# Attention layer on eight cores: two-step turns on TensorE, position corrections beside the projection, output weights prepared earlier

**Profiler page.** How to read it: one execution, slowest core, us unless ns; L and a number is a source line. 1 busy time by engine, 2 the same in 40 slices (tenths; PEclk the granted TensorE clock), 3 DMA queues, 4 the chain that set the end, 5 groups by cost and what they waited for, 6 DMA issues and landing times.

```text
span 1890.2 us, 32646 instructions; the slowest of 8 cores (1883.2 to 1890.2 us)
## 1 busy us (share of the span) xinstructions
PE 1777.9 (94%) x11150; PEld 706.3 (37%) x11314; DVE 1132.0 (60%) x1223; ACT 1226.7 (65%) x1329; POOL 130.7 (7%) x137
## 2 busy tenths in 40 slices
PE   4799999999999999999999999999996887999997
PEld 2344443333333333333333333333332232444443
DVE  5454425757576575657657476675756786544544
ACT  3122238888888998889889888988886992111111
POOL 1000101100100110010011001001000000000000
PEclk9899999999999999999999999999997998999999
DMA  6233233123112311411321131131113334313111
GB/s 195 78 101 108 82 84 88 49 36 91 63 46 47 97 57 28 104 48 49 69 72 60 28 102 45 52 71 57 63 28 98 123 84 166 101 52 105 67 45 45
DMA packets 178306, 141.03 MB, mean 75 GB/s; under 512 B 114208, under 2 KB 155296, under 8 KB 178144
## 3 DMA queue, kind: packets, MB, share of 16 engines
q1 hardware_dynamic: 161424, 79.38, 17.1%
q0 software_dynamic: 16000, 58.86, 8.2%
q10 hardware_dynamic: 720, 0.69, 0.1%
HBM read 79.98 MB, written 58.85 MB: 73 GB/s over the span
## 4 chain that ended last, share of the span: by engine, by line
PE 87%; SPq 4%; issue 4%; DMA 2%; DVE 2%; ACT 2%; ACTq 0%; DVEq 0%; POOL 0%; POOLq 0%
PE av L563 22%; PE sc L521 18%; PE fp L475 18%; PE sc L454 9%; PE sc L653 9%; PE fp L672 5%; SPq L352 2%; PE fp L497 2%; SPq L360 2%; PE av L446 2%; PE sc L537 1%; PE sc L544 1%; ACT tb L1067 1%; DMA ws<-wot 1%; DMA tb<-bavd 1%
## 5 line engine op out<-in xcount | busy, mean ns | idle before, releaser
L879 DVE TENSOR_TENSOR ac<-ac,tb 128x1024 f32<-128x1024 f32 x480 | 577.6, 1244 | 360.8 <-ACT tb L1073 360.2
L1067 ACT ACTIVATE tb<-sc,cst 128x1024 f32<-128x1024 f32 x512 | 545.6, 1117 | 148.6 <-PE sc L521 69.5
L1073 ACT ACTIVATE tb<-tb 128x1024 f32<-128x1024 f32 x512 | 513.7, 1061 | 0.0
L563 PE MATMUL av<-tb,vb 128*64 128x512 f32 x2048 | 502.4, 611 | 6.1 <-ACT tb L1073 5.0
L521 PE MATMUL sc<-qb,kb 64*128 64x512 bf16 (+8 forms) x3792 | 401.5, 341 | 27.9 <-ACT tb L1067 27.4
L475 PE MATMUL fp<-xnt,wh 128*128 128x512 bf16 x1419 | 346.3, 381 | 20.6 <-issue 17.6
L521 PEld LDWEIGHTS sc<-qb,kb 64*128 64x128 bf16 x3792 | 151.2, 95 | 347.2 <-issue 246.7
L563 PEld LDWEIGHTS av<-tb,vb 128*64 128x64 f32 x2048 | 125.5, 137 | 251.7 <-issue 249.8
L475 PEld LDWEIGHTS fp<-xnt,wh 128*128 128x128 bf16 x1536 | 132.1, 98 | 201.0 <-issue 70.7
L653 PE MATMUL sc<-xnt,kb 128*128 128x512 bf16 x752 | 168.7, 382 | 1.1 <-issue 0.3
L454 PE MATMUL sc<-kb,xnt 128*128 128x512 bf16 x497 | 132.9, 384 | 2.4 <-ACT xnt L994 1.5
(11 more groups left out here) (87 smaller groups left out, 1008.2 us busy)
## 6 DMA issues: line engine op xcount, KB each, us to landing
banddram<-pt POOLq DMA_DIRECT2D x32, 1024.0 KB, 5.0
bl<-banddram SPq DMA_DIRECT2D x576, 32.0 KB, 2.5
tb<-x SPq DMA_DIRECT2D x32, 512.0 KB, 3.5
cl<-banddram SPq DMA_DIRECT2D x576, 2.0 KB, 1.9
ws<-wat SPq DMA_DIRECT2D x16, 512.0 KB, 8.1
vb<-vdram SPq DMA_DIRECT2D x8, 1024.0 KB, 6.2
ws<-wft SPq DMA_DIRECT2D x16, 512.0 KB, 3.6
out<-vb POOLq DMA_DIRECT2D x16, 512.0 KB, 2.9
```

What stands on the lines that cost most here:

```text
L563: mm = e.matmul(AV[hh * 64:hh * 64 + 64, b * 512:b * 512 + 512], VB[:, vo:vo + 64], TB[:, to:to + 512], start=(c == 0), stop=(c == 15), ti ...
L879: e.tensor_tensor(acc, acc, tt, ALU.add).then_inc(v_add, 1)
L1067: e.activation(out=TB[:, to:to + 1024], in_=SC[g % 2][:, 0:1024], func=AF.Relu, bias=cc(SNB), scale=1.0).then_inc(a_re, 1)
L1073: e.activation(out=TB[:, to:to + 1024], in_=TB[:, to:to + 1024], func=AF.Square).then_inc(a_t, 1)
```

**Starting point.**

| what | before |
|---|---|
| median time of 3 runs | 1889.67 us (1889.51 to 2071.48) |
| the profiled execution | time 1891.74 us, span 1890.2 us (slowest core; others 1883.2 to 1890.2) |
| TensorE busy | 1777.9 us, 94% |
| ScalarE busy | 1226.7 us, 65% |
| VectorE busy | 1132.0 us, 60% |
| clip of one block, 128x1024, ScalarE | 1117 ns, x512 |
| square of one block, 128x1024, ScalarE | 1061 ns, x512 |
| first scores of the last pair | at 1407.5 us |
| last scores of the last pair | at 1560.4 us |
| first matmul of the output projection | at 1582.55 us |

**Task.**

```python
def _layernorm(x, axis=-1, eps=1e-5):
    m = jnp.mean(x, axis=axis, keepdims=True)
    v = jnp.var(x, axis=axis, keepdims=True)
    return (x - m) / jnp.sqrt(v + eps)
...
        qkv = (iQ @ Wa.T + ba).reshape(b, s, 3, H, AD)
        q = qkv[:, :, 0].transpose(0, 2, 1, 3)
        k = qkv[:, :, 1].transpose(0, 2, 1, 3)
        v = qkv[:, :, 2].transpose(0, 2, 1, 3)
        scores = jnp.einsum('bhqd,bhkd->bhqk', q, k)
        pos = jnp.arange(s)
        rp = jnp.clip(pos[None, :] - pos[:, None], -K_REL, K_REL) + K_REL
        r = rel_emb[rp]
        scores = scores + jnp.einsum('bhqd,qkd->bhqk', q, r)
        scores = scores / jnp.sqrt(jnp.asarray(AD, scores.dtype))
        t = jax.nn.relu(scores + sn_bias)
        t = t * t
        attn = t / (t.sum(-1, keepdims=True) + EPS)
        ctx = jnp.einsum('bhqk,bhkd->bhqd', attn, v)
        ctx = ctx.transpose(0, 2, 1, 3).reshape(b, s, H * AD)
        return ctx @ Wo.T + bo
...
        w_ternary = ste_quantize(weight)
        scale = jnp.maximum(jnp.mean(jnp.abs(weight)), EPS)
        return jnp.einsum('bsi,oi->bso', x, w_ternary * scale)
...
    x = x + _L0_attn_ref(_layernorm(x, axis=-1), ...)
    x = x + _L0_ffn_ref(_layernorm(x, axis=-1), L0_ffn_weight)
```

**Change tried.**

- The steps of a pair run on TensorE in turns of two: scores and differences of step s, twelve projection matmuls, scores and differences of step s+1, then four contexts (of steps s-1 and s). The row sums of both blocks stand together, each in a PSUM half of its own.
- The differences come behind both score blocks of a step; the score tiles have a counter each, and a block without differences is released ahead. The corner difference writes all 128 rows (with zero weights around it) instead of 32.
- The splits of Q, K and their weights, and the rounding of the context, go from ScalarE to VectorE.
- The output and feed-forward weights are prepared among the V tiles, written to DRAM, and read back in three transfers at the second step of the last pair.
- In the last pair VectorE clips the second block in ten of the 32 steps.
- At the start the identity has its own counter, the two first tiles are normalised side by side, the second is transposed into another PSUM tile, and later transposes stand inside the V tile before. The first output tile stands ahead of the last step's contexts.

```diff
...
+def near(ls):
+    return [b for b in range(2) if any(windows(ls // 16, ls % 16, b))]
+
+
+def first_block(ls):
+    return 1 if near(ls) == [0] else 0
+
+
+
+def by_vector(s, b):
+    return b == 1 and s // 32 == NPAIR - 1 and s % 16 >= 7 and s % 2 == 1
+
+
+
+def clips(s, b):
+    nv = sum(by_vector(i, b) for i in range(NSTEP - 32, s))
+    return s - nv, nv
 
 
...
+    def items(t):
+        return range(2 * t - 6, 2 * t - 4) if 3 <= t < 15 else ()
+
+    def stage(n):
+        return CH if n % 2 == 0 else BL
...
+            if p == NPAIR - 1 and ls == 1:
+                e.wait_ge(p_f, u_k(p, 3) + 1)
+                e.wait_ge(g_w[0], 16 * 8)
+                for part in range(3):
+                    e.dma_start(out=X[:, part * 8192:part * 8192 + 8192],
+                                in_=wp_d[:, part * 8192:part * 8192 + 8192]
+                                ).then_inc(c_wp, 16)
 
...
+                if dc == 4 and t + 1 < NT:
+                    transposes(t + 1, v_lo, a_tc, v_tc, p_t, AVB, t + 1)
                 v_part(t, dc)
...
+        def scores(s, b):
+            p, ls = s // 32, s % 32
+            h, c = ls // 16, ls % 16
             q0 = 1024 * h + 512 * b
-            bank = SC[g % 2]
-            if g >= 2:
-                e.wait_ge(a_re, g - 1)
+            bank = SC[b]
+            if s >= 1 and by_vector(s - 1, b):
+                e.wait_ge(v_re, clips(s, b)[1])
+            elif s >= 1:
+                e.wait_ge(a_re[b], clips(s, b)[0])
             else:
...
+            if b not in near(ls):
+                mm.then_inc(p_sc[b], 1)
+
+
+        def differences(s):
+            p, ls = s // 32, s % 32
+            h, c = ls // 16, ls % 16
+            for b in near(ls):
+                q0 = 1024 * h + 512 * b
+                bank = SC[b]
+                main, corner = windows(h, c, b)
                 n = p * NBL + BINDEX[(h, c)]
...
-                        bo = n % 4 * 512 + (hh * 2 + blk) * 128
+                        i0 = 128 + hh * 32 + corner[0] - (128 * c + 112)
                         mm = e.matmul(
-                            bank[:, hh * 512 + s0 - q0:hh * 512 + s1 - q0],
-                            BL[:, bo:bo + 128], IDB[:, 192 + s0 - w0:192 + s1 - w0],
+                            bank[:, hh * 512 + corner[0] - q0:hh * 512 + corner[1] - q0],
+                            CL[:, n % 4 * 128:n % 4 * 128 + 128],
+                            IDB[:, i0:i0 + corner[1] - corner[0]],
                             start=False, stop=True, skip_group_check=True)
-            if corner:
-                for hh in range(2):
...
         e.wait_ge(v_set, 2)
-        transposes(0, v_lo, a_tc, v_tc, p_t)
-        transposes(1, v_lo, a_tc, v_tc, p_t)
-        e.wait_ge(a_tc, 2)
-        e.wait_ge(v_tc, 2)
+        transposes(0, v_lo, a_tc, v_tc, p_t, AVB, 0)
+        transposes(1, v_lo, a_tc, v_tc, p_t, AVB1, 0)
+        e.wait_ge(a_tc, 1)
+        e.wait_ge(v_tc, 1)
         for dc in range(NDC):
             e.wait_ge(v_wv, dc + 1)
             v_part(0, dc)
+            if dc == 0:
+                e.wait_ge(a_tc, 2)
+                e.wait_ge(v_tc, 2)
             v_part(1, dc)
-        transposes(2, v_lo, a_tc, v_tc, p_t)
+            if dc == 6:
+                transposes(2, v_lo, a_tc, v_tc, p_t, AVB, 2)
         for t in range(2, NT):
-            if t + 1 < NT:
-                transposes(t + 1, v_lo, a_tc, v_tc, p_t)
...
+        def between(s):
             p, ls = s // 32, s % 32
-            h, c = ls // 16, ls % 16
-            hf = s // 16 - 1
-            if s < NSTEP:
-                scores(p, h, c, 0)
-                scores(p, h, c, 1)
-            if hf >= 0 and s % 16 == 1:
-                row_sum(hf, 1)
-            if p < NPAIR - 1:
-                w, r = ls // 4, ls % 4
-                base = u_base(p)
-                if ls == 0:
-                    e.wait_ge(v_w, w_q(p + 1))
-                    e.wait_ge(v_f, base - 1 if p >= 1 else 11)
-                elif ls == 16:
-                    e.wait_ge(v_w, w_k(p + 1))
-                    e.wait_ge(v_f, u_p(p + 1, 2) + 1)
-                elif r == 0:
-
-                    e.wait_ge(v_f, (0, base + 2, u_p(p + 1, 0) + 1, u_p(p + 1, 1) + 1, 0,
-                                    u_p(p + 1, 3) + 1, u_k(p + 1, 0) + 1,
-                                    u_k(p + 1, 1) + 1)[w])
-                proj(w % 2, 0 if w < 4 else 2048, w % 4, 6 * r, 6 * r + 6)
-                if ls in (6, 10, 14, 18):
-                    i = (ls - 6) // 4
-                    e.wait_ge(v_f, u_p(p + 1, i))
-                    band(p + 1, i)
-                if p == 0 and ls == 1:
-                    e.wait_ge(v_f, 10)
-                    band(0, 3)
-            if s == NSTEP - 12:
-                e.wait_ge(v_fa, 9)
-                e.matmul(FP[:, 0:1], ONE[:, :], cc(ACC), start=True,
-                         stop=True).then_inc(p_fs, 1)
-            if 1 <= s <= NSTEP:
-                context(2 * s - 2)
-                context(2 * s - 1)
-            if hf >= 0 and s % 16 == 0:
-                row_sum(hf, 0)
+            if p == NPAIR - 1:
+                return
+            w = ls // 4
+            base = u_base(p)
+            if ls == 1:
+                e.wait_ge(v_w, w_q(p + 1))
+            if ls == 17:
+                e.wait_ge(v_w, w_k(p + 1))
+            if ls % 4 == 1:
+
+                e.wait_ge(v_f, (base + 1 if p >= 1 else 11, base + 2, u_p(p + 1, 0) + 1,
+                                u_p(p + 1, 1) + 1, base + 10, u_p(p + 1, 3) + 1,
+                                u_k(p + 1, 0) + 1, u_k(p + 1, 1) + 1)[w])
+            m0 = 0 if ls % 4 == 1 else 12
+            proj(w % 2, 0 if w < 4 else 2048, w % 4, m0, m0 + 12)
+            if ls in (5, 9, 13, 17):
+                i = ls // 4 - 1
+                e.wait_ge(v_f, u_p(p + 1, i))
+                band(p + 1, i)
+            if p == 0 and ls == 1:
+                e.wait_ge(v_f, 10)
+                band(0, 3)
+
+
+
+        scores(0, 0)
+        scores(0, 1)
+        differences(0)
+        for s in range(1, NSTEP, 2):
+            if s == 1:
+                between(s)
+            scores(s, 0)
+            scores(s, 1)
+            differences(s)
+            if s > 1:
+                between(s)
+            if s + 1 < NSTEP:
+                scores(s + 1, 0)
+                scores(s + 1, 1)
+                differences(s + 1)
+                for g in range(2 * s - 2, 2 * s + 2):
+                    context(g)
+                if (s + 1) % 16 == 0:
+                    row_sum((s + 1) // 16 - 1, 0)
+                    row_sum((s + 1) // 16 - 1, 1)
 
         def wo_tile(t):
             if t == 0:
-                e.wait_ge(a_re, NG)
-                e.wait_ge(v_wo, 8)
-            if t >= 2:
+                e.wait_ge(c_wp, 48)
+            if t < 2:
+                e.wait_ge(a_re[t], clips(NSTEP, t)[0])
+                if t == 1:
+                    e.wait_ge(v_re, clips(NSTEP, t)[1])
...
+        context(NG - 4)
+        context(NG - 3)
         wo_tile(0)
+        context(NG - 2)
+        context(NG - 1)
+        row_sum(15, 0)
+        row_sum(15, 1)
         wo_tile(1)
         e.wait_ge(a_ev, 32)
...
+        def split_q(p, i):
             fo = b_q(p, i) * 512
             o = p % 2 * 4096 + i * 512
-            e.wait_ge(a_f, n_q(p, i) + 1)
+            e.wait_ge(p_f, u_q(p, i) + 1)
+            e.tensor_scalar(QB[:, o:o + 512], FP[:, fo:fo + 512], cc(BQ8 + p), None,
+                            ALU.add).then_inc(v_q, 1)
+            e.wait_ge(v_q, 2 * i + 1 if p == 0 else 8 * p + i + 1)
             e.scalar_tensor_tensor(QB[:, o + 2048:o + 2560], FP[:, fo:fo + 512],
                                    cc(BQ8 + p), QB[:, o:o + 512],
                                    ALU.add, ALU.subtract).then_inc(v_f, 1)
 
...
+        def prepare(n):
+            ws = WS[:, n % 2 * 1024:n % 2 * 1024 + 1024]
+            out = stage(n)
+            e.wait_ge(c_ws[n % 2], 16 * (n // 2 + 1))
+            if n < 8:
+                e.tensor_reduce(cc(RED + n), ws, AXX, ALU.add,
+                                apply_absolute_value=True).then_inc(v_pr, 1)
+                if n == 7:
+                    e.wait_ge(v_pr, 8)
+                    e.tensor_reduce(cc(ACC), cc(RED, 8), AXX, ALU.add).then_inc(v_fa, 1)
...
+        def clip(s, b):
+            g = 2 * s + b
+            e.wait_ge(p_sc[b], s + 1)
+            e.wait_ge(p_av, g - NTB + 1)
+            e.wait_ge(v_add, g - NTB + 1)
+            to = g % NTB * 1024
+            e.tensor_scalar(TB[:, to:to + 1024], SC[b][:, 0:1024], cc(SNB), 0.0, ALU.add,
+                            ALU.max).then_inc(v_re, 1)
+
+        for s in range(NSTEP + 7):
             p, ls = s // 32, s % 32
             hf = s // 16 - 1
+            if s + 1 < NSTEP and by_vector(s + 1, 1):
+                clip(s + 1, 1)
+
+            if p < NPAIR - 1 and ls % 4 == 3:
+                if ls < 16:
```

(198 more changed lines are left out.)

300 lines of the change are left out of this document (104 added, 196 removed).

**Predicted.** TensorE was taken to bound nearly everything before the last pair. Start -14, steady pairs -30, last pair -31 and tail -12 summed to -87, giving 1803 us; a little for new waits made it 1806, range 1780 to 1838.

**Outcome.** The edit saved 3.9% of the run time.

| | before | after |
|---|---|---|
| time | 1889.51 to 1889.99 us | 1815.77 and 1816.01 us |
| ratio of the times | | 0.9609, 95% interval 0.9581 to 0.9637 |
| the profiled execution: time, span | 1891.74, 1890.2 us | 1815.77, 1814.2 us |
| TensorE / VectorE / ScalarE busy | 1777.9 / 1132.0 / 1226.7 us | 1712.1 / 1228.8 / 1140.3 us |

The time fell by about 74 us. (Executions in which one die ran slower than the other at a lower granted clock, one of four before and two of four after, are left out; with them the medians are 1889.83 and 1887.93 us.) The same landmarks on TensorE in both traces say where it fell; the last column adds up to the difference of the spans.

What follows compares the result with a forecast made beforehand.

Steps and rivals of the forecast that it cites:

- a step that had been priced at almost nothing: Steady pairs: differences placed behind both score blocks save "a little more" than the 0.13 us per change between matmul kinds.
- the steady pairs: TensorE's turns of two steps: fewer matmul changes and moved differences save 0.27 us a turn, 112 turns, -30 us.
- The forecast way to slower: Steady turns: four contexts in a row starve ScalarE, turn about 11 us instead of 10.1, total about 1940; slower 0.02.
- The start: Before the steady pairs: first transposes save perhaps 7 us, third tile's about 10, weight preparation costs a few; net about -14.
- The last pair: Last pair's scores: without weight preparation, 32 steps at 3.9 us less ten clips partly won, about 120 instead of 153: -31.
- The tail: Around 1560 to 1600 us: output tile ahead of last contexts removes most of 12 us idle and some slow time: -12.

**Why the total was right and its terms were not.**

The prediction was 1806 us with a range of 1780 to 1838; the kernel took 1815.8. The total came out within 10 us by luck: one term was too small by 17 us, and the three others were too large by 25 us in all, with 3.4 us more given back in the last phase, which had no term. More than half of the largest gain came from a step that had been priced at almost nothing.

**Main cause: the steady pairs, forecast -30 us, measured -47.** TensorE waited there for no other engine in either kernel, and its own work became shorter at the joints between matmuls of different shape and type: a pair of heads went from 162.58 to 154.80 us. From pair 1's second step to the last pair's first scores, six pairs, the trace lost 47.6 us of the total 76. The forecast had 4.3 us for each of seven pairs; six gained 7.8 each, and pair 0 nothing. The prediction reasoned that a turn of two steps has four changes between score, projection and f32 context matmuls where two steps had six, at about 0.13 us each. That was right in size: a step without differences took 4.67 us, so two took 9.34, and a turn without them takes 9.08 (4.10 from scores through the projection, 4.98 from scores through four contexts); and with the turns alone, the differences put back as they were, a pair took 158.57 us, 4.0 less. The step that failed is the one that gave the position differences only "a little more". Changed alone in the kernel before, they took 4.7 us off a pair (157.92). With the corner alone made 32 rows wide again in its own tile shape, a pair took 157.19 us, 2.4 us longer: mostly 0.19 to 0.20 us in a step where a projection follows the corner, and 0.10 to 0.11 us where the contexts follow it. The place of the differences behind both score blocks, together with the order of the clips that goes with it, was worth another 1.4 us. In the timeline the four main matmuls and the two corner ones stood 0.22 us apart with the narrow corner and 0.13 us with the wide one. The Trainium skill, TensorEngine Tiling (Array Packing), section Key Properties, says that changing the tiling mode, and not just the tile, drains TensorE; by that rule a corner of shape 128*32 behind matmuls of shape 128*128 pays two changes more than the wide corner ahead of a projection, which is 128*128 too, and one more ahead of contexts, which are 128*64 and want a change in any case. The trace agrees, with 0.20 and 0.11 us; that the time goes into a drain, no run here shows.

Nothing hid the gain: the waits of TensorE in that stretch were at most 0.7 us each in both kernels. The splits that moved from ScalarE to VectorE can then have brought no time there by themselves, though whether ScalarE would have fitted into the new turns with them was not tried; without them it just fitted, as was said.

**The forecast way to slower did not occur.** It had ScalarE starving during four contexts in a row with only two score tiles, which would make a turn 11 us long (by its own terms, 0.9 us for 112 turns, that loses about 101 us and not 110). ScalarE did stand idle, at most 2.7 us at a time and 102 us in all between 570 and 1300 us, but it always caught up, likely during the twelve projection matmuls between two scores: TensorE did not wait for a clip, and a turn without row sums took 9.1 to 9.9 us.

**The start, forecast -14 us, measured -9.** The forecast had 7 us for the first transposes, no longer held up by the identity, 10 for a wait of 9.84 us ahead of later transposes, and 3 given back. The first failed in size: the first transposes then waited for their own layer norm and came at 16.40 instead of 18.58 us, 2.2 us earlier. The wait of 9.84 us, which the forecast put ahead of the third tile, belongs to the fourth, and shrank to 2.65 us without going away; shorter waits around the second tile added to the gain, and the first projection, behind the fourth V tile, came 13.7 us earlier (73.64 instead of 87.36) where 17 were forecast. Up to the first scores 4.6 us of that were given back, among the V tiles, where VectorE now also prepares the output weights (35.78 us busy of 55 from 130 us on, against 26.80 of 54 in the like stretch before): TensorE waited 1.49 us for a transposed tile's copy and 1.59 us for a layer norm there, and the rest the records don't name. That the preparation is to blame was not tried alone. Pair 0 then gave nothing: it lost what the turns won to waits of 3.56 us for the next pair's Q weights, 2.10 us for a clip and 2.73 us for a difference's load.

**The last pair, forecast -31 us, measured -15.** The forecast had 120 us between the first and last scores instead of 153 (which makes 33, not 31); the stretch took 156.4 us before and 141.3 after. Three things were missing from the sum. First, the prepared weights have to come back: 6 MB in three transfers, put on the queue of the differences' loads at the second step. Behind them issuing four loads took 11.99 us instead of 2.53, TensorE stood 7.58 us, and the clock fell (0.50 granted from 1384 to 1388 us). With the read-back moved to the tenth step the stretch from the pair's second step to the first output matmul shortened by 11.2 us and the kernel took 1806.6 to 1809.3 us. The Trainium skill, DMA: Bandwidth & Descriptors, section Two DMAs through the same engine are not ordered, says that within one queue of one DMA engine descriptors start in order; the trace agrees: four loads issued right behind the 6 MB landed 18.7 us after their issue, against 2.3 us in that stretch with the read-back moved. Second, the prediction priced a step by ScalarE at 3.9 us and took off about half of the ten clips given to VectorE. The 3.9 was right (a turn took 7.80 us with all clips on ScalarE), but with ScalarE relieved, the next scores still wait for the first block's clip, and a turn only fell to 7.5 to 7.7; the ten clips are worth about 3 us in all (1817.8 to 1822.5 us without them, 1816 with, and the intervals of the two ratios overlap). Third, not every turn is ScalarE's 7.8 us or less: with the read-back moved, the turns that contain differences still took 7.9 to 9.2 us, and the one with the row sums 9.7, some 8 us together over turns of 7.5 to 7.8.

**The tail, forecast -12 us, measured -7.8, and -3.4 given back in the last phase.** The forecast counted most of the 12 us in which TensorE stood idle there. The output tile ahead of the last contexts did fill TensorE, as forecast, and held back the row sums: VectorE stood 9.11 us for them, and its chain of reciprocals, rounding and layer norm, some 20 us long, started 6.8 us later than with the row sums ahead of the tile. TensorE then stood 9.69 us and began the last phase at the lower clock (transposes of 1.87 us, where 1.06 is the time at full clock; 0.82 granted from 1520 to 1545 us). In that order the stretch was 5.5 us shorter and the kernel took 1808.9 to 1811.7 us. The step that failed counted the idle time that was to be filled, and not the chain on the other engine whose first link was put behind the filling.

**What to carry to other kernels.**

On a TensorE that never waits, the gain lay in the joints: count each change of tile shape and type, those of the small matmuls too, because a few tiny ones in a shape of their own cost 2.4 us a pair here, where reordering whole blocks brought 4.0. Work moved out of a phase may come back as a transfer; put its read-back where nothing small and urgent stands behind it in the same queue. Filling an idle engine helps only if the filling does not stand ahead of the operation that another engine's longest chain starts from.

**What was not expected of the hardware.**

- A corner of two matmuls written to 32 rows in a 128*32 shape cost more than the same corner written to all 128 rows with zero weights: 0.20 us more between 128*128 matmuls, 0.11 us more ahead of 128*64 ones, 2.4 us a pair.
- Four loads of 32 KB took up to 11.99 us to issue behind 6 MB on the same queue, and 2.53 us otherwise.
- The parts did not add up exactly: 4.0 and 4.7 us a pair alone, 7.8 together.
